# Graph layer with layernorm: loading and splitting the first sixteen blocks in smaller pieces on two queues

### Which function is being tuned?

```python
def reference(x, adj, L0_gnn_t, L0_gnn_weight):       # x 4096x256, adj 4096x4096, W 256x256, float32
    ts = t[0]
    support = x @ weight
    h = (1.0 - ts) * support + ts * (adj @ support)
    return _layernorm(x + h, axis=-1)                 # mean and variance of each row, eps 1e-5
```

### What does the change do?

Chunk 0 is loaded and split by a list of pieces: six of one block, five of two, then four of four. The first four feature pieces are rounded by VectorE (`tensor_copy`) and their remainders formed by GpSimd; from the fifth block on ScalarE rounds the features and VectorE forms their remainders. The first four adjacency pieces are issued from ScalarE's queue, everything else from SyncE's. The weights, before the first issue on ScalarE's queue, are now issued on SyncE's after the piece of blocks 10 and 11. The first hi-by-hi multiplies of block 0 wait only for the rounded parts. Eight filler multiplies run instead of nine. Chunks 1 to 7 have the same instructions as before.

```diff
-WARM = 9
+WARM = 8
+PIECES = ((0, 1), (1, 1), (2, 1), (3, 1), (4, 1), (5, 1), (6, 2), (8, 2), (10, 2), (12, 2), (14, 2),
+          (16, 4), (20, 4), (24, 4), (28, 4))
...
+    EARLY = sum(first < GROUP for first, _ in PIECES)
+    RING_PIECES = sum(first < RING * GROUP for first, _ in PIECES)
...
         @block.sync
...
             load_x(0)
-            for b in range(GROUP):
-                landed = a0_loaded[b] if b < GROUP - 1 else a_loaded[0]
-                sp.dma_start(a_raw[:, 0, b], adjT[0, :, b]).then_inc(landed, 16)
-            sp.dma_start(t_col[:, :], t.partition_broadcast(P)).then_inc(t_loaded, 16)
-            for g in range(1, GROUPS):
-                load_x(g)
-                load_adj(0, g)
+            load_x(1)
+            for p in range(2, len(PIECES)):
+                load_x(p)
+                if p >= 4 and p < RING_PIECES:
+                    load_adj_piece(p)
+                if p == 5:
+                    sp.dma_start(t_col[:, :], t.partition_broadcast(P)).then_inc(t_loaded, 16)
+                if p == 8:
+                    sp.dma_start(w_raw[:, :, :], W.rearrange("(k p) n -> p k n", p=P)).then_inc(w_loaded, 16)
+                if p >= RING_PIECES:
+                    load_adj(0, PIECES[p][0] // GROUP)
             load_adj(1, 0)
...
         @block.scalar
...
+            def a_high_piece(p):
+                j, n = PIECES[p]
+                act.wait_ge(a0_loaded[p], 16)
+                nc.scalar.activation(a_hi[:, j // GROUP, j % GROUP:j % GROUP + n],
+                                     a_raw[:, j // GROUP, j % GROUP:j % GROUP + n], ACT.Copy).then_inc(a0_hi_ready, 1)
...
-            act.dma_start(w_raw[:, :, :], W.rearrange("(k p) n -> p k n", p=P)).then_inc(w_loaded, 16)
+            for p in range(4):
+                load_adj_piece(p)
             act.preload_act_table_set("sqrt_and_others")
...
+            for p in range(len(PIECES)):
+                if p >= EARLY:
+                    x_high(p)
+                if p < RING_PIECES:
+                    a_high_piece(p)
+                else:
+                    if p == RING_PIECES:
+                        act.wait_ge(w_loaded, 16)
+                        nc.scalar.activation(w_hi[:, :, :], w_raw[:, :, :], ACT.Copy).then_inc(w_hi_ready, 1)
+                    a_high(0, PIECES[p][0] // GROUP)
...
         @block.vector
...
+            for p in range(len(PIECES)):
+                if p < EARLY:
+                    x_high(p)
                 else:
-                    dve.wait_ge(a_hi_ready[0], 1)
...
+                    x_low(p)
+                if p < RING_PIECES:
+                    a_low_piece(p)
+                else:
+                    if p == RING_PIECES:
+                        dve.wait_ge(w_hi_ready, 1)
+                        nc.vector.tensor_tensor(w_lo[:, :, :], w_raw[:, :, :], w_hi[:, :, :].bitcast(f32), ALU.subtract
+                                                ).then_inc(w_lo_ready, 1)
...
+                    a_low(0, PIECES[p][0] // GROUP)
...
         @block.tensor
...
+            def first_piece():
+                pe.wait_ge(x0_hi_ready, 1)
+                pe.wait_ge(a0_hi_ready, 1)
+                for k in range(KT):
+                    nc.tensor.matmul(agg[0][k][:, :], x_hi[:, 0, k * P:(k + 1) * P], a_hi[:, 0, 0],
+                                     start=True, stop=False)
+                pe.wait_ge(a0_lo_ready, 1)
...
+            def piece(p):
+                j, n = PIECES[p]
+                pe.wait_ge(a0_lo_ready, p + 1)
+                if p < EARLY:
+                    pe.wait_ge(x0_lo_ready, p + 1)
+                else:
+                    pe.wait_ge(x_lo_ready, p - EARLY + 1)
+                for b in range(j, j + n):
                     for k in range(KT):
-                        done = products(0, 0, b, b, k, b == 0, False)
-                done.then_inc(a_used[0], 1)
+                        done = products(0, b // GROUP, b, b % GROUP, k, False, False)
+                if (j + n) % GROUP == 0:
+                    done.then_inc(a_used[j // GROUP], 1)
...
-            first_group()
-            for g in range(1, GROUPS):
+            first_piece()
+            for p in range(1, RING_PIECES):
+                piece(p)
+            for g in range(RING, GROUPS):
                 group(0, g)
```

More of the change, by code:

```diff
@@ L26, in gnn_layernorm_kernel, with piece_after @@
     assert GROUPS == 2 * RING and KT == 2 and TILES == GROUP
+    EARLY = sum(first < GROUP for first, _ in PIECES)
+    RING_PIECES = sum(first < RING * GROUP for first, _ in PIECES)
+    def piece_after(blocks):
+        return sum(first < blocks for first, _ in PIECES)
     ctx = ExitStack()
@@ L80, in gnn_layernorm_kernel @@
         t_loaded, omt_ready = sem("t_loaded"), sem("omt_ready")
-        x_loaded = sems("x_loaded", X_RING)
+        x_loaded = sems("x_loaded", len(PIECES))
+        x0_hi_ready, x0_lo_ready = sem("x0_hi_ready"), sem("x0_lo_ready")
         x_hi_ready, x_lo_ready = sem("x_hi_ready"), sem("x_lo_ready")
-        a0_loaded = sems("a0_loaded", GROUP - 1)
+        a0_loaded = sems("a0_loaded", RING_PIECES)
         a0_hi_ready, a0_lo_ready = sem("a0_hi_ready"), sem("a0_lo_ready")
@@ L109, in _, with load_x, load_adj_piece @@
         def _(sp):
[L110 to L114, removed]
+            def load_x(p):
+                j, n = PIECES[p]
+                if j // GROUP >= X_RING:
+                    if j // GROUP == X_RING:
+                        sp.wait_ge(x0_lo_ready, EARLY)
+                    else:
+                        sp.wait_ge(x_lo_ready, piece_after((j // GROUP - X_RING + 1) * GROUP) - EARLY)
+                sp.dma_start(x_raw[:, j // GROUP % X_RING, j % GROUP:j % GROUP + n], x_sta[:, j:j + n]
+                             ).then_inc(x_loaded[p], 16)
+            def load_adj_piece(p):
+                j, n = PIECES[p]
+                sp.dma_start(a_raw[:, j // GROUP, j % GROUP:j % GROUP + n],
+                             adjT[j // GROUP, :, j % GROUP:j % GROUP + n]).then_inc(a0_loaded[p], 16)
             def load_adj(c, g):
                 slot = g % RING
-                if turn(c, g):
-                    sp.wait_ge(a_lo_ready[slot], turn(c, g))
+                if turn(c, g) == 1:
+                    sp.wait_ge(a0_lo_ready, piece_after((slot + 1) * GROUP))
+                else:
+                    sp.wait_ge(a_lo_ready[slot], turn(c, g) - 1)
                 sp.dma_start(a_raw[:, slot], adjT[c * GROUPS + g]).then_inc(a_loaded[slot], 16)
@@ L170, in _, with load_adj_piece, x_high @@
         def _(act):
-            def x_high(g):
-                act.wait_ge(x_loaded[g % X_RING], 16 * (g // X_RING + 1))
-                nc.scalar.activation(x_hi[:, g * GROUP:(g + 1) * GROUP], x_raw[:, g % X_RING], ACT.Copy
-                                     ).then_inc(x_hi_ready, 1)
+            def load_adj_piece(p):
+                j, n = PIECES[p]
+                act.dma_start(a_raw[:, j // GROUP, j % GROUP:j % GROUP + n],
+                              adjT[j // GROUP, :, j % GROUP:j % GROUP + n]).then_inc(a0_loaded[p], 16)
+            def x_high(p):
+                j, n = PIECES[p]
+                act.wait_ge(x_loaded[p], 16)
+                nc.scalar.activation(x_hi[:, j:j + n], x_raw[:, j // GROUP % X_RING, j % GROUP:j % GROUP + n], ACT.Copy
+                                     ).then_inc(x_hi_ready, 1)
+            def a_high_piece(p):
+                j, n = PIECES[p]
+                act.wait_ge(a0_loaded[p], 16)
+                nc.scalar.activation(a_hi[:, j // GROUP, j % GROUP:j % GROUP + n],
+                                     a_raw[:, j // GROUP, j % GROUP:j % GROUP + n], ACT.Copy).then_inc(a0_hi_ready, 1)
             def a_high(c, g):
                 slot = g % RING
-                act.wait_ge(a_loaded[slot], 16 * (turn(c, g) + 1))
-                if turn(c, g):
-                    act.wait_ge(a_used[slot], turn(c, g))
+                act.wait_ge(a_loaded[slot], 16 * turn(c, g))
+                act.wait_ge(a_used[slot], turn(c, g))
                 nc.scalar.activation(a_hi[:, slot], a_raw[:, slot], ACT.Copy).then_inc(a_hi_ready[slot], 1)
@@ L234, in _, with x_low @@
         def _(pool):
[L235 to L239, removed]
+            def x_low(p):
+                j, n = PIECES[p]
+                pool.wait_ge(x0_hi_ready, p + 1)
+                nc.gpsimd.tensor_tensor(x_lo[:, j:j + n], x_raw[:, j // GROUP % X_RING, j % GROUP:j % GROUP + n],
+                                        x_hi[:, j:j + n].bitcast(f32), ALU.subtract).then_inc(x0_lo_ready, 1)
             def scale_xt(c):
@@ L247, in _ @@
             nc.gpsimd.memset(z_hi[:, 0].bitcast(f32), 0.0).then_inc(zeros_ready, 1)
-            for g in range(GROUPS):
-                x_low(g)
+            for p in range(EARLY):
+                x_low(p)
             nc.gpsimd.memset(eps_col[:, :], EPS).then_inc(eps_ready, 1)
@@ L262, in a_low @@
                 slot = g % RING
```

(71 more changed lines are left out.)

### Where does the old version spend its time?

The page is one execution under the profiler, slowest core; times in us unless marked ns, Lnnn a source line. Parts: engine busy times, 40 slices in busy tenths (PEclk is TensorE's granted clock), DMA queues, the critical chain, the costliest instruction groups (busy, mean ns, idle before and its releaser), DMA issues.

```text
span 391.9 us, 4200 instructions
## 1 busy us (share of the span) xinstructions
PE 379.8 (97%) x1745; PEld 316.7 (81%) x1745; DVE 226.8 (58%) x273; ACT 145.1 (37%) x104; POOL 48.1 (12%) x24
## 2 busy tenths in 40 slices
PE   5999999999999999999999999999999999999993
PEld 3778888888888888888888888888888888888883
DVE  2399966645676436834568436664467643693215
ACT  4676333422523334232342334243242333523002
POOL 3599720001000100001000010001000010000000
PEclk9999999999999999999999999999999999999998
DMA  7999995565654755566655766566466475321001
GB/s 239 424 419 377 368 379 194 207 232 202 258 216 161 268 197 186 209 217 224 256 204 176 264 215 232 174 218 222 181 261 216 161 268 212 121 102 50 0 1 54
DMA packets 17666, 83.88 MB, mean 214 GB/s; under 512 B 1776, under 2 KB 6128, under 8 KB 9584
## 3 DMA queue, kind: packets, MB, share of 16 engines
q1 hardware_dynamic: 17088, 83.11, 57.9%
q10 hardware_dynamic: 560, 0.52, 0.4%
HBM read 79.43 MB, written 4.19 MB: 213 GB/s over the span
## 4 chain that ended last, share of the span: by engine, by line
PE 91%; DVE 3%; DMA 3%; SPq 1%; ACT 1%; issue 0%; ACTq 0%
PE agg L393 28%; PE agg L395 28%; PE agg L394 28%; DMA a_raw<-in_adjT 3%; DVE a_lo L264 2%; PE out_ps L436 2%; PE out_ps L435 2%; PE out_ps L434 2%; DVE w_lo L331 1%; ACT a_hi L181 0%; SPq L142 0%; SPq L113 0%; DVE stats L363 0%; ACT x_raw L227 0%; PE out_ps L446 0%
## 5 line engine op out<-in xcount | busy, mean ns | idle before, releaser
L264 DVE TENSOR_TENSOR a_lo<-a_raw,a_hi 128x2048 fp32r<-128x2048 f32 x63 | 155.7, 2479 | 128.6 <-ACT a_hi L181 128.5
L393 PE MATMUL agg<-a_hi,x_hi 128*128 128x512 f32 x512 | 200.6, 392 | 4.5 <-DVE a_lo L325 3.5
L394 PE MATMUL agg<-a_lo,x_hi 128*128 128x512 f32 x512 | 200.3, 391 | 0.0
L395 PE MATMUL agg<-a_hi,x_lo 128*128 128x512 f32 x512 | 200.1, 391 | 0.0
L181 ACT ACTIVATE a_hi<-a_raw 128x2048 fp32r<-128x2048 f32 x63 | 120.6, 1915 | 146.3 <-PE agg L395 137.2
L393 PEld LDWEIGHTS agg<-a_hi,x_hi 128*128 128x128 f32 x512 | 96.8, 189 | 25.9 <-issue 4.2
L395 PEld LDWEIGHTS agg<-a_hi,x_lo 128*128 128x128 f32 x512 | 96.7, 189 | 20.3
L394 PEld LDWEIGHTS agg<-a_lo,x_hi 128*128 128x128 f32 x512 | 96.7, 189 | 19.9
L243 POOL TENSOR_TENSOR xt<-xt,omt_col 128x1024 f32<-128x1024 f32 x8 | 17.7, 2213 | 260.2 <-DMA xt<-in_xT 260.2
L237 POOL TENSOR_TENSOR x_lo<-x_raw,x_hi 128x1024 fp32r<-128x1024 f32 x8 | 27.5, 3455 | 11.7 <-ACT x_hi L173 11.7
L188 ACT ACTIVATE z_hi<-z 128x512 fp32r<-128x512 f32 x14 | 8.9, 634 | 25.3 <-DVE z L277 25.3
(11 more groups left out here) (58 smaller groups left out, 72.5 us busy)
## 6 DMA issues: line engine op xcount, KB each, us to landing
a_raw<-in_adjT SPq DMA_DIRECT2D x63, 1024.0 KB, 4.8
x_raw<-in_x SPq DMA_DIRECT2D x8, 512.0 KB, 6.9
xt<-in_xT SPq DMA_DIRECT2D x8, 512.0 KB, 5.7
rows<-in_x SPq DMA_DIRECT2D x7, 512.0 KB, 5.7
out<-x_raw SPq DMA_DIRECT2D x7, 512.0 KB, 3.0
a_raw<-in_adjT SPq DMA_DIRECT2D x4, 256.0 KB, 6.2
w_raw<-in_W ACTq DMA_DIRECT2D x1, 256.0 KB, 4.6
out<-x_raw SPq DMA_DIRECT2D x2, 128.0 KB, 1.9
```

The source lines that it names most:

```text
L264: nc.vector.tensor_tensor(a_lo[:, slot], a_raw[:, slot], a_hi[:, slot].bitcast(f32), ALU.subtract).then_inc(a_lo_ready[slot], 1)
L393: nc.tensor.matmul(bank, x_hi[:, j, cols], a_hi[:, slot, b], start=first, stop=False)
L394: nc.tensor.matmul(bank, x_hi[:, j, cols], a_lo[:, slot, b], start=False, stop=False)
L395: return nc.tensor.matmul(bank, x_lo[:, j, cols], a_hi[:, slot, b], start=False, stop=last)
```

### How long did it take before?

| | |
|---|---|
| time, median of 3 runs | 393.43 us (393.12 to 393.83) |
| the profiled execution's own time | 393.61 us |
| its span in the trace | 391.9 us |
| TensorE multiplies busy | 379.8 us, 97% of the span |
| VectorE busy | 226.8 us, 58% |
| ScalarE busy | 145.1 us, 37% |
| GpSimd busy | 48.1 us, 12% |
| chain that ended last | TensorE 91%, VectorE 3%, DMA 3% |

### What did the forecast say?

The prediction bounded the lag at 29.46 us by TensorE's start (6.5 to 8 us) and the feed (6.8 us); 6.8 to 8 us instead of 12.7 gains 4.7 to 5.9 us, giving 387.9 us, between 385.9 and 390.3.

### Faster or slower?

The edit saved 1.4% of the run time.

The changed kernel takes 388.22 us (median of 4 runs, 387.96 to 388.95) against 393.63 us for the kernel before, run beside it. The ratio is 0.9862, 95% interval 0.9847 to 0.9878: about 5.4 us, or 1.4%, faster. The profiled execution took 388.26 us, with a span of 386.4 us; before, the span was 391.9 us, so the two traces differ by 5.5 us.

A forecast was written before the change was run, and what follows sets the result against it.

The forecast's parts named there:

- all that could be won: TensorE ahead of 29.46 us: a lag of 12.7 us, expected to fall to 6.8 to 8 us.
- The first multiply: TensorE's first real multiply: at about 5.5 us instead of 9.09, with the first block landing at 4.6 instead of 6.88.
- The slow start: TensorE's first multiplies: cost about 2.5 us in group 0 before the change, perhaps still 1 to 2.5 us after it.
- this side of the sum: Start of TensorE: first multiply at about 5.5 us plus 1 to 2.5 us lost gives a lag of 6.5 to 8 us.
- the feed at block 16: Blocks 16 to 19: landing near 24.8 us, ready near 29.2; after 22.4 us of multiplies the lag is 6.8 us.
- the move of feature remainders to VectorE: VectorE takes over feature remainders while GpSimd stops beside it; neither exceeds TensorE's 5.6 us per group.
- The way to the other side: Small pieces starve TensorE, slow start lasts three groups: lag 14.5 us, 395.2 us; chance of slower 0.03.

### Why was the prediction right?

It foretold 387.9 us, between 385.9 and 390.3, and faster; measured were 388.22 us and a ratio of 0.9862 (0.9847 to 0.9878).

**The main cause.** The gain of 5.4 us is one group of multiplies (the 24 on four blocks) done sooner by 29.4 us, and it needs two parts of the change together. The early first loads let TensorE start at 5.56 instead of 9.09 us; the pieces of one and two blocks behind block 3 let it go on. With the early loads kept but blocks 4 to 15 in pieces of four, the kernel took 394.09 us, a ratio of 1.0007 (0.9994 to 1.002) to the kernel before: the whole gain was gone, since TensorE had done the first four blocks near 12.6 us and then idled 3.88 us until the next four were split, and started slow again. With the small pieces kept but the first loads in the old order the kernel took 391.12 us, so without the early loads 2.5 us of the gain remain. Nothing plus 2.5 us is not 5.4: the other 2.9 us exist only with both. The old order delays both the first multiply and the pieces behind it (blocks 16 to 19 were ready 1.9 us later); which of the two costs more, and whether the order, the second queue or the later weights matters, was not run.

**What bounds the kernel.** The prediction placed all that could be won ahead of 29.46 us, since from there on the multiplies followed one another without a gap. That held: the lead at 29.4 us works out to 5.48 us (24 multiplies of 0.227 us, and 0.04 us), and the traces' spans differ by 5.5.

**The first multiply.** It was put at about 5.5 us, right behind the fillers, with the first block landed at 4.6 us; the trace shows 5.56 us, 0.40 us after the last filler, with a rounding from 4.78.

**The slow start, the term that was mis-sized in kind.** The prediction charged 1 to 2.5 us to a slow start, multiplies at half pace after the first. The first four blocks did lose 1.3 us, but only about 0.4 of that to two slow multiplies; the rest was waiting for pieces. With the eight fillers taken out, 14 multiplies ran slow instead of two in the traced execution, and the kernel still took 388.55 us: the slow multiplies mostly filled the time of those waits. So this side of the sum, a lag of 6.5 to 8 us from the start, came out right by luck. It did no harm because the other side, the feed at block 16, is the one that binds.

**The feed at the first piece of four.** The lag is the time by which TensorE at 29.4 us is behind a row of multiplies that starts with the span and loses nothing. The prediction bounded it by the first piece of four blocks: blocks 16 to 19 were put at landing near 24.8 us and ready near 29.2; their rounding began at 25.12 and they were ready at 29.37, with TensorE waiting 0.33 us. With the prediction's 22.4 us for the 16 blocks ahead, that is a lag of 7.0 us, where 6.8 to 8 was foretold. By the 0.227 us a multiply that the rows show, the lags are 7.7 us, and 13.1 in the kernel before, and their difference is again the gain. Since TensorE already waits for block 16, an earlier start alone would have won nothing more by these rows; a faster feed alone, about 0.5 us (29.42 less the 28.93 at which block 15 makes way).

**GpSimd.** The prediction took the move of feature remainders to VectorE to be harmless and counted no gain from it. That held: with them back on GpSimd the kernel took 388.33 us, against 388.22.

**The way to the other side.** The prediction's way to a slower kernel, 395.2 us, was that small pieces keep starving TensorE, so that it stays slow for three groups. With these piece sizes it does not occur. In the runs it is large pieces that starve TensorE: with four-block pieces from block 4 on it idled 3.88 us and started slow again, and the whole gain was gone (394.09 us).

### What carries over to other kernels?

An earlier first load is worth only as much as the next pieces can follow: work out, for each piece, when it is split and when the compute engine runs out of the one before. A piece of four blocks was held by 4.2 us of splitting between landing and the first multiply on it (1.91 rounding, 2.29 remainder), a piece of two by 2.3 us, while the bytes came in at nearly the same rate (408 and 399 GB/s from 10 to 20 us). So cut the pieces small until the feed has a lead. Whether they may as well stay small after that was not run. Test the parts of such a change together and apart: one part that measures nothing alone (ratio 1.0007) can carry half of the gain.

### What did the runs show of the hardware?

- With the early loads kept but blocks 4 to 15 in pieces of four, TensorE idled 3.88 us. After that the granted clock stood at 0.50 for the next 5.36 us of steady work: 12 multiplies of 512 columns took 5.29 us, where 12 at full pace take 2.72. The Trainium skill, page "TensorE: Matmul & The Clock Gate", section "Wait — 56ns, not 53.3ns?", gives 426.7 ns from start to start for 512 columns at 1.2 GHz; the trace agrees, with 0.43 us from 17.23 to 17.66 us in that stretch. It gives 215.7 ns at 2.4 GHz; this kernel shows 0.227 us, 5% more, and here the measurement decides.
- The granted clock reads full where the trace has no record of it. The run without fillers shows it, in the windows view of 0 to 10 us:

```profile
0.00:10.00 10.00, 4.37 (x10) 3.43 (x11) 4.04 (x8) 4.60 (x7) 3.30 (x9) 1.00 0.74 236
```

  All ten multiplies of that stretch run at half pace, and the clock column says 1.00. But the first clock record of this trace starts at 11.80 us, where the pace becomes full (the multiplies at 11.74 and 12.01 us); the column counts the time before it as full. In the changed kernel the first record starts at 6.40 us, and there too the pace becomes full (6.49 us). So ahead of the first record read the distance between the starts of multiplies.
- With the feature remainders back on GpSimd, VectorE's remainder of the weights took 2.63 us beside a GpSimd instruction that ended at 26.59 us; it took 0.68 us in the changed kernel, where GpSimd is idle. The Trainium skill, page "SBUF — State Buffer", section "Who interferes with whom", states that a VectorE instruction with two inputs in SBUF contends with a GpSimd instruction that reads SBUF. The rows agree: VectorE ended 0.55 us after GpSimd, about its time alone.
